# Mixture of experts after a deformable convolution: dense experts replaced by blocks of routed rows

**Trace summary.** How to read it: one execution, slowest core, us unless ns; L and a number is a source line. 1 busy time by engine, 2 the same in 40 slices (tenths; PEclk the granted TensorE clock), 3 DMA queues, 4 the chain that set the end, 5 groups by cost and what they waited for, 6 DMA issues and landing times.

```text
span 3134.2 us, 73433 instructions
## 1 busy us (share of the span) xinstructions
PE 3004.0 (96%) x22688; PEld 2777.5 (89%) x22688; DVE 2832.6 (90%) x7881; ACT 2055.5 (66%) x3818; POOL 1456.9 (46%) x1198
## 2 busy tenths in 40 slices
PE   5886799999999999999999999999999999999998
PEld 5776699999999999999999999999999999999997
DVE  6898999999999999999999999999999999999984
ACT  5554566666766666666667666766666666676664
POOL 3232744545455554454554455444545445544430
PEclk9998999999999999999999999999999999999999
DMA  9997867777777767766767777677767777767750
GB/s 283 283 266 231 316 230 233 231 231 233 230 233 235 230 224 231 236 226 233 232 228 237 232 231 231 226 231 230 232 231 231 232 231 232 234 225 231 233 166 14
DMA packets 248292, 719.81 MB, mean 230 GB/s; under 512 B 41627, under 2 KB 75315, under 8 KB 247867
## 3 DMA queue, kind: packets, MB, share of 16 engines
q0 software_dynamic: 165888, 604.05, 58.8%
q1 hardware_dynamic: 82363, 115.24, 12.0%
HBM read 647.54 MB, written 71.65 MB: 229 GB/s over the span
## 4 chain that ended last, share of the span: by engine, by line
PE 78%; DVE 9%; issue 5%; ACT 4%; SPq 1%; DMA 1%; DVEq 1%; POOL 0%; ACTq 0%
PE ps L971 23%; PE ps L986 21%; PE ps L1002 19%; PE ps L946 9%; DVE samp L699 3%; ACT moe L496 2%; PE ps L1043 2%; PE ps L959 1%; DVE moe L737 1%; PE ps L1055 1%; DVE xres L599 1%; DMA sets<-xres 1%; DVE small L721 1%; ACT h_hi L508 1%; SPq L266 1%
## 5 line engine op out<-in xcount | busy, mean ns | idle before, releaser
L375 POOL DMA_INDIRECT work<-table,set_b x576 | 699.6, 1215 | 680.1 <-DVE samp L699 569.3
L375 POOL DMA_INDIRECT work<-table,set_a x576 | 678.0, 1177 | 705.8 <-DVE samp L699 591.0
L542 ACT ACTIVATE sT_hi<-ps 128x512 fp32r<-128x512 f32 x576 | 343.8, 597 | 808.0 <-PE ps L946 807.9
L971 PE MATMUL ps<-cw,sT_hi 128*128 128x256 f32 x4608 | 864.3, 284 | 0.2 <-ACT sT_lo L469 0.2
L971 PEld LDWEIGHTS ps<-cw,sT_hi 128*128 128x128 f32 x4608 | 745.0, 189 | 44.2 <-DVE sT_lo L705 2.2
L986 PE MATMUL ps<-tnT_hi,big 128*128 128x512 f32 x2048 | 766.8, 415 | 1.8 <-ACT moe L511 1.8
L1002 PE MATMUL ps<-big,h_hi 128*128 128x256 f32 x4096 | 744.7, 280 | 6.1 <-DVE moe L737 6.0
L699 DVE SCALAR_TENSOR_TENSOR samp<-work,set_a,samp 128x256 f32<-128x256 f32 x1728 | 721.4, 477 | 5.0 <-ACT samp L463 1.9
L699 DVE SCALAR_TENSOR_TENSOR samp<-work,set_b,samp 128x256 f32<-128x256 f32 x1728 | 717.9, 478 | 4.2 <-ACT samp L463 1.4
L971 PE MATMUL ps<-cw,sT_lo 128*128 128x256 f32 x2304 | 652.3, 283 | 0.0
L1002 PEld LDWEIGHTS ps<-big,h_hi 128*128 128x128 f32 x4096 | 638.0, 188 | 15.6 <-issue 5.4
(11 more groups left out here) (113 smaller groups left out, 3360.4 us busy)
## 6 DMA issues: line engine op xcount, KB each, us to landing
table<-work SPq DMA_DIRECT2D x128, 256.0 KB, 5.1
work<-in_x SPq DMA_DIRECT2D x32, 512.0 KB, 5.6
resid<-work SPq DMA_DIRECT2D x32, 512.0 KB, 5.7
xres<-resid SPq DMA_DIRECT2D x32, 512.0 KB, 4.4
out<-moe SPq DMA_DIRECT2D x64, 256.0 KB, 2.7
work<-table,set_a POOLq DMA_INDIRECT x576, 5.3
work<-table,set_b POOLq DMA_INDIRECT x576, 5.2
moe<-in_w SPq DMA_DIRECT2D x2, 2048.0 KB, 8.5
```

The lines of the kernel that those rows point to most:

```text
L375: pool.indirect_dma_start(out=work[:, n % SLOTS, :], out_offset=None, in_=table_flat, in_offset=bass.IndirectOffsetOnAxis(ap=set_sb[n // H ...
L542: act.activation(sT_hi[:, m % 2, :, :, :].rearrange("p q k n -> p (q k n)"), bank(m % 2), ACT.Copy).then_inc(s_shi, 1)
L971: ins = pe.matmul(ps[:, 2 + j // 2, (j % 2) * C:(j % 2 + 1) * C], h[:, m % 2, q, k, :], cw[:, t, k, part * C:(part + 1) * C], start=t == 0 ...
```

**Starting point.**

| | before |
|---|---|
| median of 3 runs | 3134.62 us (3133.71 to 3135.31) |
| span of the profiled execution | 3134.2 us |
| PE busy | 3004.0 us (96%), 22688 instructions |
| DVE busy | 2832.6 us (90%), 7881 |
| ACT busy | 2055.5 us (66%), 3818 |
| POOL busy | 1456.9 us (46%), 1198 |
| DMA | 719.81 MB, mean 230 GB/s; software queue 604.05 MB |
| chain that ended last | PE 78%, DVE 9%, issue 5%, ACT 4% |

**Task.**

```python
x = x + _L0_conv_ref(_ln_c(x), conv_weight, conv_bias, offset_w, offset_b)
t = _to_tokens(x)
t = t + _L0_ffn_ref(_ln_t(t), router_w, w1, b1, w2, b2)
x = _from_tokens(t, x)

def _moe(tokens, router_w, w1, b1, w2, b2):        # NUM_EXPERTS 8, TOP_K 2, D = 256
    logits = tokens @ router_w.T
    probs = softmax(logits)
    rw, re = top_k(probs, 2)
    rw = rw / maximum(rw.sum(-1, keepdims=True), 1e-12)
    combine = zeros((N, 8)).at[arange(N)[:, None], re].set(rw)
    out = tokens
    for e in range(8):
        h = gelu(tokens @ w1[e] + b1[e])
        out = out + combine[:, e:e + 1] * (h @ w2[e] + b2[e])
    return out
```

**Modification.** The experts no longer run on every token. After routing, each token's rank within its expert is counted with matmuls, and its normalized row is scattered twice by indirect DMA into regions of `xs` in DRAM, one region per expert, for segments of four tiles. A table of 40 blocks of 128 rows per segment (expert and first row) is built on VectorE. An iteration of phase B handles ten blocks as five units of two: load, transpose, split, multiply with the expert's first weights chosen by a register, gelu, transpose, split, multiply, store back to the same rows. Four iterations after that GpSimd gathers each token's two result rows, and VectorE weights and adds them. `xs` is filled with zeros first, a third in phase A and the rest in iterations 1 to 8. The block loop lags routing by a segment, and the results by another, so phase B has 41 iterations, of which 32 have a convolution. The router's matmuls become plain float32.

```diff
+SG = 4
+SEGS = G // SG
+CAP = SG * TOK
+BLOCKS = 2 * CAP // P + NE
+STEPS = BLOCKS // 2
+UPI = STEPS // SG
+XROWS = NE * CAP + NE * P
+REGIONS = 3
+I_MOE, I_COMB = SG + 1, 2 * SG + 1
+I_END = I_COMB + G
+MOE_AT = [2, 5, 8, 11, 14]
+COMB_AT = [6, 9, 12, 15]
+A_TURN = 16
...
+        def parts(at):
+            return at < G, 1 <= at <= G, I_MOE <= at < G + I_MOE, I_COMB <= at
...
+            def zero_rows(r, at, p, n):          # SyncE
+                sp.dma_start(xs[ds(at, n * p), :].rearrange("(n p) c -> p n c", p=p),
+                             zero_row[0:p, :].rearrange("p (n c) -> p n c", n=1).broadcast_to([p, n, C])).then_inc(s_xz[r], 16)
...
+                if on(i, 0):
+                    zero_rows(0, XROWS // G * i, XROWS // G // 8, 8)
...
+            def load_blocks(i, k, rows):
+                u = UPI * (i - I_MOE) + k
+                if not isinstance(u, int) or u > 0:
+                    sp.wait_ge(s_xt, u)
+                for q in range(2):
+                    sp.dma_start(xg[:, q, :], xs[ds(rows[q], P), :]).then_inc(s_xg, 16)
+            def store_blocks(i, k, rows):
+                sp.wait_ge(s_y, UPI * (i - I_MOE) + k + 1)
+                for q in range(2):
+                    sp.dma_start(xs[ds(rows[q], P), :], ystage[:, q, :]).then_inc(s_ys, 16)
...
+                if 1 <= at <= 6:
+                    zero_rows(1 if at < I_MOE else 2, XROWS + XROWS // SG * (i - 1), P, XROWS // SG // P)
...
+                    if scat and n < 8:           # GpSimd, n of 36 taps
+                        scatter(n)
+                    if comb and n >= 10 and (n - 10) % 3 == 0 and n < 34:
+                        gather_y((n - 10) // 3)
...
+            def blocks(i, m):                    # ScalarE
+                for k, at in enumerate(MOE_AT):
+                    u = UPI * (i - I_MOE) + k
...
+                    if m == at + 3:
+                        act.wait_ge(s_l2, u + 1)
...
+                        act.activation(ystage.rearrange("p q c -> p (q c)"), bank(5), ACT.Copy).then_inc(s_y, 1)
+                    if m == at:
+                        act.wait_ge(s_xt, u + 1)
...
+                        act.activation(xT_hi, bank(4), ACT.Copy).then_inc(s_xhi, 1)
+                    if m == at + 1:
+                        act.wait_ge(s_l1, u + 1)
...
+                        act.activation(hfull[:, :, :].rearrange("p q c -> p (q c)"), bank(5), ACT.Gelu).then_inc(s_g, 1)
+                    if m == at + 2:
+                        act.wait_ge(s_ht, u + 1)
...
+                        act.activation(hT_hi[:, :, :, :].rearrange("p q f n -> p (q f n)"), bank(4), ACT.Copy).then_inc(s_hhi, 1)
...
+            def blocks_low(i, m):                # VectorE, after the pair's corners
+                for k, at in enumerate(MOE_AT):
+                    u = UPI * (i - I_MOE) + k
+                    if m == at:
+                        dve.wait_ge(s_xhi, u + 1)
+                        dve.tensor_tensor(xT_lo, bank(4), xT_hi.bitcast(f32), ALU.subtract).then_inc(s_xlo, 1)
+                    if m == at + 2:
+                        dve.wait_ge(s_hhi, u + 1)
+                        dve.tensor_tensor(hT_lo.rearrange("p q f n -> p (q f n)"), bank(4),
+                                          hT_hi[:, :, :, :].rearrange("p q f n -> p (q f n)").bitcast(f32),
+                                          ALU.subtract).then_inc(s_hlo, 1)
...
+            def blocks_turn(i, m):               # TensorE
+                for k, at in enumerate(MOE_AT):
+                    u = UPI * (i - I_MOE) + k
+                    if m == at:
+                        pe.wait_ge(s_xg, 32 * (u + 1))
...
+                        turn(4, [xg[:, q, n * P:(n + 1) * P] for q in range(2) for n in range(CC)]).then_inc(s_xt, 1)
+                    if m == at + 2:
+                        pe.wait_ge(s_g, u + 1)
+                        turn(4, [hfull[:, q, n * P:(n + 1) * P] for q in range(2) for n in range(CC)]).then_inc(s_ht, 1)
+            def blocks_mul(i, m, experts):
...
+                    if m == at + 3:
+                        pe.wait_ge(s_hlo, u + 1)
+                        for q in range(2):
+                            e_ = experts[k][q]
+                            o_ = ps[:, 5, q * C:(q + 1) * C]
+                            for n in range(2):
+                                for h, w in ((hT_hi, w2h), (hT_hi, w2l), (hT_lo, w2h)):
+                                    pe.matmul(o_, h[:, q, n, :], w[:, ds(e_, 1), n, :].rearrange("p a n -> p (a n)"),
+                                              start=n == 0 and h is hT_hi and w is w2h, stop=False)
+                            ins = pe.matmul(o_, pick[:, 1, :], bparts[:, ds(e_, 1), :].rearrange("p a n -> p (a n)"),
+                                            start=False, stop=True)
+                        ins.then_inc(s_l2, 1)
+                    if m == at + 1:
+                        pe.wait_ge(s_xlo, u + 1)
...
                 for m in range(PAIRS):           # TensorE, phase_b
                     if samp_:
                         transpose_pair(i, m, first)
+                    if moe_:
+                        blocks_turn(i, m)
+                    if prev and m == A_STAT + 3:
+                        route(i, at, m)
                     if samp_ and m >= 1:
                         conv_pair(i, m - 1, first)
...
                     if samp_ and m in LOW_PE:
                         low_pair(i, m)
+                    if moe_:
+                        blocks_mul(i, m, experts)
```

More of the change, by code:

```diff
@@ L110, in build @@
         mv = sm(24, 8).rearrange("p (j s) -> p j s", j=TILES)
[L111 to L125, removed]
+        var_eps, std, rstd, shift = [sm(32 + 4 * n, 4) for n in range(4)]
+        lm, ex, pr, top = [sm(48 + 32 * n, 32).rearrange("p (j e) -> p j e", j=TILES) for n in range(4)]
@@ new lines, in build @@
+        rk, sel = lm, ex
+        eqrk, eq = [sm(112 + 64 * n, 64).rearrange("p (q j e) -> p q j e", q=2, j=TILES) for n in range(2)]
+        slot = sm(240, 8)
+        slot_now, slot_old = sm(248, 8).bitcast(u32), sm(256, 8).bitcast(u32)
+        run, runm, start = [sm(264 + NE * n, NE) for n in range(3)]
+        rstd1 = sm(288, 4)
+        topi_f = cst[:, P:C_IOTA].rearrange("p (j e) -> p j e", j=TILES)
+        topi = cst[:, C_SEL:C_SEL + 32].rearrange("p (j e) -> p j e", j=TILES).bitcast(u32)
@@ new lines, in build @@
+        mx, ssum, rsum, s2, s2m, rs2 = [cst[:, C_SEL + 32 + 4 * n:C_SEL + 36 + 4 * n] for n in range(6)]
+        gate = sb("gate", [P, 8 * RING])
+        slots = sb("slots", [P, 8 * RING])
+        tb = xout[0:1, :, :].rearrange("p k n -> p (k n)")
+        t_cnt, t_n, t_end, t_e, t_s, t_r = tb[:, 0:8], tb[:, 8:16], tb[:, 16:24], tb[:, 24:64], tb[:, 64:104], tb[:, 104:144]
+        t_gt = tb[:, 144:272].rearrange("p (e j) -> p e j", e=NE)
+        t_tri = tb[:, 272:336].rearrange("p (e f) -> p e f", e=NE)
@@ L234, in _ @@
             sp.dma_start(stage_w[:, NC_:NC_ + NO_], off_w).then_inc(s_wload, 16)
[L235 to L238, removed]
+            sp.dma_start(rw[:, :, :].rearrange("p k n -> p (k n)"), router_w).then_inc(s_wload, 16)
             sp.wait_ge(s_zero, ZEROS)
@@ L308, in _, with rows_of, phase_b @@
                 sp.wait_ge(s_res[q], 16 * (G // 2))
-            load_resid(0)
-            def phase_b(i, samp_, prev, tail, next_):
+            sp.wait_ge(a_ot, G)
+            for n in range(2):
+                sp.dma_start(b_raw[n:n + 1, :].rearrange("a (e k p) -> a e k p", e=NE, k=2),
+                             bass.AP(b1.tensor, 0, [[0, 1], [2, NE], [1, 2], [2 * NE, P]]),
+                             allow_slow_non_contiguous=True).then_inc(s_braw, 16)
+                sp.dma_start(b_raw[2 + n:3 + n, :], b2.rearrange("(a e) n -> a (e n)", a=1)).then_inc(s_braw, 16)
+            def rows_of(i, k):
+                at = 2 * UPI * ((i - I_MOE) % (2 * SG)) + 2 * k
+                return [sp.value_load(rows_tab[0:1, ds(at + q, 1)], min_val=0, max_val=REGIONS * XROWS - P) for q in range(2)]
+            def load_blocks(i, k, rows):
[8 more added lines that the diff above has]
+                    sp.dma_start(xs[ds(rows[q], P), :], ystage[:, q, :]).then_inc(s_ys, 16)
+            def phase_b(i, at):
+                samp_, prev, moe_, comb = parts(at)
+                rows = {}
+                if comb:
+                    c = i - I_COMB
+                    sp.wait_ge(s_bs, 16 * (c + 1))
+                    if at > I_COMB:
+                        sp.wait_ge(s_f, 2 * c)
+                    sp.dma_start(cb.rearrange("p j c -> p (j c)"),
+                                 based[ds(c, 1), :, :].rearrange("a p n -> (a p) n")).then_inc(s_cb, 16)
                 if samp_ and prev:
@@ L314, in phase_b @@
                     load_set(i, 1)
-                    sp.wait_ge(s_ev, 2 * i)
-                    load_resid(i)
[L317 to L332, removed]
+                if moe_:
```

(192 more changed lines are left out.)

479 lines of the change are left out of this document (236 added, 243 removed).

**Effect.** The kernel now needs 61.8% more time.

The kernel takes 5071.19 us (median of 4 runs, 5068.15 to 5085.06) where the one before takes 3134.97 us beside it: a ratio of 1.618, 95% interval 1.616 to 1.621. The profiled execution spans 5067.2 us.

What follows compares the result with a forecast made beforehand. In-order waits inside pairs were expected to decide: VectorE's 71 us plus 37 us of waits, 108 us, 27 times (2,916 us), plus 335, 60, 280 and 350 us, sum 3,941; predicted 3,920 us, range 3,550 to 4,200.

Steps and rivals of the forecast that it cites:

- the forecast's sum: Whole kernel: first phase, iterations without blocks, 27 with blocks and tail add to 3,941 us, stated as 3,920 us.
- the five iterations without blocks: After the first phase: one iteration without experts 60 us, four with routing alone 280 us.
- VectorE's own work would be 71 us per iteration: Middle iterations: VectorE loses low halves and expert sums, gains ten low halves, eight gathered adds, some twenty small steps: 71 us.
- TensorE would need only 66 us per iteration: Middle iterations: of 288 expert matmuls per tile some 140 of 256 columns stay, taking TensorE from 86.5 to near 66 us.
- VectorE would wait 37 us per iteration inside its pairs: Pairs with block steps: four waits of 5 us, one of 2 and five of 3 add 37 us to VectorE's work.
- The opposite case, waits hidden in slack: Rival: iterations take VectorE's 71 us, tail 250 us, ending near 2,850 us; faster given 0.07, within 0.2% 0.01.
- The first phase would end near 335 us: Before the first gathers: DMA, busy at 0.92, gains 18 MB of zero rows and the phase ends near 335 us.
- The tail of 350 us: After the gathers: five iterations of blocks only, 25 units of about 11 us in series, and four of results: 350 us.

**Why the prediction was right in direction and far too small.**

**The main cause.** The largest part of the loss came because each block step was put into the same pair of taps (18 to an iteration), on engines that work in order, as the step that it needs. Placing those steps later, with the same work, took the kernel from 5071.2 to 4196.7 us, 874 of the 1,936 us lost; an iteration went from 131.3 to 100.8 us, with 87 us before the change. The granted clock rose along with it, from 0.79 to 0.86 in the middle to 0.89, so these 874 us hold the clock's share too. The layout of the zero rows cost another 164 us, shown by changing only that.

The order does not explain the whole slowdown: with it mended the kernel is still 1,060 us slower than the one before. By that run's trace 250 us of them lie before the first sample gather, 385 us between the first and the last, and 424 us in the tail behind the last. The tail (456 us longer in the changed kernel) is read from the traces; no run changed it alone.

**Where the forecast's sum went wrong.** The sum was 3,941 us and the profiled execution took 5,067, 1,126 us more: 196 us in the first phase, 91 us in the five iterations without blocks (431 us instead of 340; the DMA was 0.84 busy there, and what held them no run tried), 629 us in the 27 with blocks, and 210 us in the tail. The range ended at 4,200 us, so the terms that failed are above all the length of the waits in an iteration, then the tail and the first phase.

**VectorE's own work would be 71 us per iteration: right.** It was busy 538 us of 1,000 in the middle, 70.6 us of an iteration of 131.3.

**TensorE would need only 66 us per iteration: wrong.** It was busy 668 us of 1,000, 87.7 us per iteration, as much as before with a sixth fewer instructions: 0.170 us for each where it was 0.138. Two steps failed. The forecast's 66 us are some 477 instructions, and 516 were counted: the 40 transposes that the blocks need (304 in 1,000 us) were left out, about 5 us. The larger error is the time for an instruction, taken from a stretch in which TensorE never paused at a granted clock of 1.00. Now it stands 2.2 us in each pair waiting for corners, and the clock is 0.79 to 0.86. In one pair, after such a wait of 2.25 us, twelve convolution products took 2.9 us from the first start to the last end, 0.213 us from one to the next for 256 columns, which is 1.2 GHz; a few us earlier another twelve took 1.7 us. The Trainium skill, TensorE: Matmul & The Clock Gate, Part 1: The HAM clock gate, says that the throttled state is the default and activity lifts it; the trace agrees, with 1.00 before and 0.5 to 0.6 in the tail.

**VectorE would wait 37 us per iteration inside its pairs: right place, too small.** The waits stand before the low parts, VectorE's halves of the split that a unit (two blocks of 128 rows) needs. VectorE waited 5.9 us before each low part of the rows (5 us forecast in four units, 2 us in the fifth) and 4.3 us before each of the hidden values (3 us forecast): 10.2 us for a unit, 51 us for five. The chain is the one forecast: transposes, the convolution of the pair before, the second product of the previous unit, two copies. In one such wait the transposes took 1.30 us (1.1 forecast), the convolution, at 1.2 GHz, 2.56 us (1.7), and the second product 2.4 us (1.9). Another 8.4 us per iteration, not in the sum, are two waits, for the ranks and at the iteration's start (64 us in 1,000). So 70.6 + 51 + 8.4 = 130 us, against 108 us forecast: 27 iterations came to 3,545 us instead of 2,916, the largest miss. How much of it is the clock alone stays open: four added products per pair raised the granted clock only to 0.89 and saved 68 us.

**The opposite case, waits hidden in slack, did not come.** The forecast's rival was that the waits hide in other engines' slack. They don't hide because the engine that waits is also the one that feeds the others: behind a low part stand VectorE's next corners, and behind those the transposes of TensorE, which waited for corners 178 us of 600. With the low parts moved a pair later, VectorE's waits nearly vanished and ScalarE's took over, and only when ScalarE's were moved too did the time fall further.

**The first phase would end near 335 us: wrong.** It ended at 531 us. The forecast counted 18 MB as bytes over a DMA that was 0.92 busy; the DMA was then only 0.66 busy. Each step's zero rows went out from 68 partitions, and SyncE's next issue, a store, took about 4.1 us instead of 0.35 us, step after step. With the same rows written from 32 partitions that issue took 0.36 us and the first gather came at 357 us, against 285 us before the change, so at most some 70 us are left for the bytes. The Trainium skill, DMA: Bandwidth & Descriptors, section on why a DMA increments its semaphore by 16, says that the number of DMA engines is the largest number up to 16 that divides the slowest dimension of both sides; by that rule an estimate is 4 engines for 68 partitions and 16 for 32. The time agrees; which engines carried it no view here shows.

**The tail of 350 us: too small.** It took 560 us from the last gather. The four iterations with results alone took 77 us, as forecast (about 75), so the miss lies ahead of them. Some 46 us pass between the last gather and the first unit of an iteration that holds only blocks, for which the sum has no term. The 25 units then run one after the other, as forecast, but some 16 us apart instead of 11, and 23 to 25 us where an iteration ends between them: 436 us instead of 275. One unit, 16.05 us long, from one copy of the rows' high part to the next:

```profile
4602.52 0.60 ACT big L671
...
4603.15 0.70 DVE ow L1064
4603.85 1.69 issue
4605.54 1.64 PE ps L1298 x6
...
4607.69 1.58 PE ps L1298 x6
...
4609.81 0.60 ACT hfull L676
...
4614.17 1.28 PE ps L1282 x6
...
4615.95 1.58 PE ps L1282 x6
...
4618.57 0.60 ACT big L671
```

Six products take 1.6 us where they take 0.9 us at the higher clock, and 1.69 us pass before the first of them with nothing to wait for in the profile; in the program TensorE loads the two expert numbers into registers there. That those loads take the time is argued, not shown.

**What to carry to other kernels.**

Fewer instructions on the busiest engine help only if the order lets it run. When a new chain of steps goes through engines that work in order, place each step a pair (or whatever the loop's step is) after the one it needs; and when one engine has been cleared, look for the same wait on the next. Price such a chain at the slower clock as well: here the granted clock was lower where TensorE waited in it (0.79 to 0.86 in the middle, 0.57 in the tail). Count the tail in which the chain runs with nothing beside it. Choose how a transfer is laid over partitions, not only its bytes.

**What the runs showed that was not expected.**

- How a 544-row store is laid over partitions decided the time of other DMAs' issues: 32 partitions of 17 rows in place of 68 of 8 moved the start of the gathers from 531 to 357 us.
- With pauses of 2.2 us on average in each pair the granted clock stood at about 0.8, and about 1.2 us of added matmuls in each pair only brought it to 0.89.
- TensorE's busy time per iteration stayed at 87 us with a sixth fewer instructions, so busy time alone said nothing of the work removed.
